# First attention of a two-block kernel: one projection split into bf16 parts that are placed by selection products, and contexts computed by groups of four heads

## The edit

One fp32 projection per batch with the plain weight goes to `PA[:, 0:T]`. ScalarE rounds it to bf16 (`ph`), VectorE subtracts to get the low part (`pl`). Products with a 0/1 selection matrix (`sel`), which contract over 32 partitions each, copy the parts to their rows of the operands for `qs` and `ks` separately, in two halves of four heads; a one-row product adds the mask row for absent keys, as -1 for each present key, with +1 from the bias of ScalarE's copy. ScalarE copies both operands out of PSUM; VectorE's four passes per batch are gone. GpSimd makes a bf16 copy of the mask. The scores of one half of the partitions are now followed by the transposed scores of the other half. The contexts are grouped by four heads that share probabilities of one half of the batch, so that the first group starts within the turn; the rows of `Wo` are reordered on the host accordingly. The order of the work inside the turns of PE, ACT and DVE changes with it. Parts of the diff that only rename semaphores, and those that move the mask's storage, are left out here.

```diff
 LHOT = LPC * P
 
 
-C_ID, C_TRI, C_EV, C_SQ, C_SK, C_ROWS = 0, P, 2 * P, 2 * P + 1, 2 * P + 2, 2 * P + 3
+C_ID, C_TRI, C_EV, C_SEL = 0, P, 2 * P, 2 * P + 1
 HS = 32
+C_ROWS = C_SEL + HS
 ROW_MAX, ROW_MAX_LOW, ROW_ABSENT = 3, 7, 11
 GROUP = P // HS
 RSQRT = 0x5f3759df
...
     c[:, C_ID:C_ID + P] = np.eye(P)
     c[:, C_TRI:C_TRI + P] = p[:, None] < p[None, :]
     r = p % 64
-    c[:, C_SQ] = np.where((p % 4 == 2) | (r == ROW_ABSENT), -1, 0)
-    c[:, C_SK] = np.where(p % 4 == 1, -1, np.where((r == ROW_MAX) | (r == ROW_MAX_LOW), 1, 0))
-    c[:, C_EV] = (r == ROW_MAX) | (r == ROW_MAX_LOW)
+    c[:, C_SEL:C_SEL + HS] = p[:, None] % HS == np.arange(HS)
+    c[:, C_EV] = (r == ROW_MAX) | (r == ROW_MAX_LOW) | (r == ROW_ABSENT)
     c[:, C_ROWS:C_ROWS + SLOTS] = np.arange(SLOTS)
     c[:, C_V] = p % LUT
     c[:, C_G:C_G + LG] = p[:, None] // LUT == np.arange(LG)
...
 
         xall = f32(B, T).rearrange("p (b t) -> p b t", b=B)
         mk = f32(2, T).rearrange("p (b t) -> p b t", b=2)
-        absent = bf(B, T)[0:1].rearrange("p (b t) -> p b t", b=B)
+        present = bf(2, T).rearrange("p (b t) -> p b t", b=2)
         at_c = at[0]
         c_hi = bf(KT, TOK).rearrange("p (k t) -> p k t", k=KT)
         c_lo = bf(KT, TOK).rearrange("p (k t) -> p k t", k=KT)
...
 
 
         wq1 = sb("wq1", [P, P])
-        wq3 = sb("wq3", [P, PAIRS, 2, 16, 4])
+        sel = sb("sel", [P, 2, 2, 2, 16, 4], BF16)
+        ph = sb("ph", [P, T], BF16)
+        pl = sb("pl", [P, T], BF16)
         wo1 = sb("wo1", [P, P])
         lutc = sb("lutc", [P, 2])
         lutw = sb("lutw", [P, 2, LG], BF16)
         nbig = sb("nbig", [P, KT, B])
         xs = part([P, 2, T])
         xm = part([P, 2, T])
-        absent_row = sb("absent_row", [1, P], BF16)
+        minus_row = sb("minus_row", [P, P], BF16)
         qs = part([P, 2, PAIRS * T], BF16)
         ks = part([P, 2, PAIRS * T], BF16)
         nmax = sb("nmax", [P, PAIRS, 2, KT])
...
 
             def load_mask(b, par):
                 if not (isinstance(b, int) and b < 2):
-                    sp.wait_ge(S["xm"], b - 1)
+                    sp.wait_ge(S["present"], b - 1)
                 sp.dma_start(mk[:, par, :], cond[bass.ds(b, 1), :].broadcast_to([P, T])).then_inc(S[f"mk{par}"], 16)
 
             sp.dma_start(xall[:, 0:2], x[0:2].rearrange("b d t -> d b t")).then_inc(S["x"], 16)
             load_mask(0, 0)
-            sp.dma_start(present, cond.rearrange("(o b) t -> o b t", o=1)).then_inc(S["cond"], 16)
             sp.dma_start(wq1[:], wqT).then_inc(S["wq"], 16)
             sp.dma_start(cst[:], consts).then_inc(S["cst"], 16)
             load_mask(1, 1)
...
                 pool.wait_ge(S[f"mk{par}"], 16 * half + 16)
                 nc.gpsimd.tensor_tensor(xm[:, par, :].unsqueeze(1), xall[:, bass.ds(b, 1), :], mk[:, par, :].unsqueeze(1),
                                         ALU.mult).then_inc(S["xm"], 1)
+                nc.gpsimd.tensor_copy(present[:, par, :], mk[:, par, :]).then_inc(S["present"], 1)
 
             def body(i, par, half, before=True, after=True):
                 if after:
...
             pool.wait_ge(S["pq"], 2)
             projected(2, 0, 1)
             pool.wait_ge(S["idxs"], 16)
-            pool.wait_ge(S["absent"], 2)
             for c in range(2):
                 pool.dma_start(spread[:, c, :], hot_rows(c)).then_inc(S[f"hot_first{c}"], 16)
             body(1, 1, 1, before=False)
...
             act.dma_start(lutc[:, 0:1], lut).then_inc(S["lut"], 16)
             act.wait_ge(S["ones"], 2)
             nc.scalar.activation(rden[:, 0:1], wz[:], ACT.Exp).then_inc(S["warm"], 1)
-            act.wait_ge(S["cond"], 16)
-            for o in (slice(0, 2), slice(2, B)):
-                nc.scalar.activation(absent[:, o], present[:, o], ACT.Identity, scale=-1.0, bias=1.0).then_inc(S["absent"], 1)
-
             def fixed():
 
                 act.wait_ge(S["cst"], 16)
 
 
             fixed()
+
+            def high(b):
+                act.wait_ge(S["pp"], b + 1)
+                unless_first(act, S["pq"], 2 * b)
+                nc.scalar.copy(ph[:], PA[:, 0:T]).then_inc(S["ph"], 1)
 
             def stacks(b, par, h):
                 o = slice(h * 512, (h + 1) * 512)
                 act.wait_ge(S["pq"], 2 * b + h + 1)
                 if not (isinstance(b, int) and b < 2):
                     act.wait_ge(S["st"], 8 * (b - 2) + 4 + 4 * h)
-                nc.scalar.activation(ks[:, par, o], PA[:, o], ACT.Identity, bias=cst[:, C_EV:C_EV + 1]).then_inc(S["hi"], 1)
+                both = PA[:].rearrange("p (n k t) -> p n k t", n=2, k=2)
+                nc.scalar.copy(qs[:, par, o].rearrange("p (n t) -> p n t", n=2), both[:, :, 0, :]).then_inc(S["k3"], 1)
+                nc.scalar.activation(ks[:, par, o].rearrange("p (n t) -> p n t", n=2), both[:, :, 1, :], ACT.Identity,
+                                     bias=cst[:, C_EV:C_EV + 1]).then_inc(S["k3"], 1)
 
             def values(b, par):
                 act.wait_ge(S["v"], b + 1)
...
 
             def exps(b, c, s):
                 unless_first(act, S["ctx"], b)
-                act.wait_ge(S["st"], 8 * b + 2 * c + s + 1)
+                act.wait_ge(S["st"], 8 * b + 2 * c + (1 - s) + 1)
                 o = slice(s * 512, (s + 1) * 512)
                 nc.scalar.activation(probs[:, c, o], PC[:, o], ACT.Exp, scale=SCALE0).then_inc(S["ex"], 1)
 
...
                 act.dma_start(spread[:, par, :], hot_rows(c)).then_inc(S[f"hot{par}"], 16)
 
             for b in range(2):
+                high(b)
                 for h in range(2):
                     stacks(b, b, h)
             act.wait_ge(S["ones"], 4)
...
             def body(i, par, before=True, after=True):
                 if before:
                     load_hot(i, par)
-                for c in range(2):
-                    for s in range(2):
-                        exps(i - 1, c, s)
+                if after:
+                    high(i + 1)
+                exps(i - 1, 0, 1)
+                exps(i - 1, 0, 0)
+                values(i - 1, 1 - par)
+                exps(i - 1, 1, 1)
+                exps(i - 1, 1, 0)
                 if after:
                     stacks(i + 1, 1 - par, 0)
+                exps(i - 1, 2, 1)
+                if before:
+                    context_out(i - 2)
                 exps(i - 1, 2, 0)
-                values(i - 1, 1 - par)
-                exps(i - 1, 2, 1)
-                for s in range(2):
-                    exps(i - 1, 3, s)
+                exps(i - 1, 3, 1)
                 if before:
                     looked_up(i - 2)
-                    context_out(i - 2)
+                exps(i - 1, 3, 0)
                 if after:
                     stacks(i + 1, 1 - par, 1)
 
...
                 load_hot(c, c % 2)
             for c in range(4):
                 for s in range(2):
-                    exps(LAST, c, s)
+                    exps(LAST, c, 1 - s)
                 if c == 0:
                     values(LAST, 1)
                 if c == 1:
...
         def _(pe):
             mm = nc.tensor.matmul
 
-            pe.wait_ge(S["wq3"], 4)
-            pe.wait_ge(S["absent_row"], 2)
+            pe.wait_ge(S["sel"], 5)
+            pe.wait_ge(S["minus_row"], 2)
             pe.wait_ge(S["cst"], 16)
             pe.wait_ge(S["init"], 2)
             pe.wait_ge(S["wq"], 16)
 
-            def project(b, par, pr):
-                if pr == 0:
-                    pe.wait_ge(S["xm"], b + 1)
-                if pr % 2 == 0:
-                    unless_first(pe, S["k3"], 2 * b + pr // 2 - 1)
-                if pr == 0 and isinstance(b, int):
-                    pe.wait_ge(S["absent"], 1 if b < 2 else 2)
-                o = slice(pr * T, (pr + 1) * T)
-                mm(PA[:, o], wq3[:, pr].rearrange("p a b c -> p (a b c)"), xm[:, par, :], start=True, stop=False)
-                ins = mm(PA[:, o], absent_row[:], absent[0:1, bass.ds(b, 1), :], start=False, stop=True)
-                if pr % 2:
-                    ins.then_inc(S["pq"], 1)
+            def project(b, par):
+                pe.wait_ge(S["xm"], b + 1)
+                unless_first(pe, S["k3"], 4 * b)
+                mm(PA[:, 0:T], wq1[:], xm[:, par, :], start=True, stop=True).then_inc(S["pp"], 1)
+
+            def place(b, par, h):
+                if h == 0:
+                    pe.wait_ge(S["ph"], b + 1)
+                    pe.wait_ge(S["pl"], b + 1)
+                    pe.wait_ge(S["present"], b + 1)
+                else:
+                    pe.wait_ge(S["k3"], 4 * b + 2)
+
+                def part(k, n, low):
+                    r = slice((2 * h + n) * HS, (2 * h + n + 1) * HS)
+                    return mm(PA[:, n * 512 + k * T:n * 512 + (k + 1) * T], sel[r, k, low].rearrange("p s d g -> p (s d g)"),
+                              (pl if low else ph)[r, :], start=not low, stop=bool(low and not k))
+
+                for k in range(2):
+                    for low in range(2):
```

(178 more changed lines are left out.)

## What the kernel has to compute

```python
def _L0_cond_ref(x, mask, Wq, Wo):
    NH = 8
    NEG = -1e+30
    B, D, T = x.shape
    dk = D // NH
    scale = 1.0 / jnp.sqrt(jnp.asarray(dk, x.dtype))
    xt = jnp.transpose(x, (0, 2, 1))
    q = xt @ Wq.T
    qh = q.reshape(B, T, NH, dk).transpose(0, 2, 1, 3)
    scores = scale * jnp.einsum('bhqd,bhkd->bhqk', qh, qh)
    cmask = mask[:, None, None, :]
    rmask = mask[:, None, :, None]
    logits = (scores * cmask + (1.0 - cmask) * NEG) * rmask
    attn = jax.nn.softmax(logits, axis=-1)
    ctx = jnp.einsum('bhqk,bhkd->bhqd', attn, qh)
    ctx = ctx.transpose(0, 2, 1, 3).reshape(B, T, D)
    out = ctx @ Wo.T
    return jnp.transpose(out, (0, 2, 1))
...
x = x + _L0_ffn_ref(_L0_cond_ref(x, cond_2048, L0_cond_Wq, L0_cond_Wo), ...)
x = x + _L1_ffn_ref(_L1_cond_ref(x, cond_2048[:, None, :], ...), ...)
```

## The kernel as it stood

| stretch (us) | what runs | PE busy | DVE busy | ACT busy | granted clock |
|---|---|---|---|---|---|
| 18 to 60 | first turns of the batch loop | 40.16 | 33.41 | 16.72 | 1.00 |
| 60 to 100 | batch loop | 40.00 | 32.12 | 18.99 | 0.83 |
| 100 to 150 | batch loop | 49.96 | 45.69 | 27.52 | 1.00 |
| 150 to 200 | batch loop | 49.96 | 45.69 | 27.79 | 1.00 |
| 200 to 232 | end of the batch loop | 29.94 | 21.22 | 12.88 | 0.64 |

### Profiler output for the unedited kernel

One profiled execution on the slowest core, in us unless ns is written; L12 is line 12 of the kernel. 1 busy time (PEld: TensorE's weight loads), 2 busy tenths in 40 slices (PEclk: granted clock), 3 DMA queues, 4 the chain that ended last, 5 costly groups with the idle time before them and its releaser, 6 DMA issues.

```text
span 732.3 us, 15228 instructions
## 1 busy us (share of the span) xinstructions
PE 633.2 (86%) x4986; PEld 373.0 (51%) x4987; DVE 448.9 (61%) x990; ACT 313.3 (43%) x546; POOL 119.1 (16%) x145
## 2 busy tenths in 40 slices
PE   5999999999998899999468777776369999999992
PEld 2455555555554555556234444444136566666661
DVE  3788699999966334433389999998613333333330
ACT  3345364546433433234377777776012222222220
POOL 3111112121330100000000000000032323223321
PEclk9999699999966899999799999999579999999996
DMA  8734333434383000000745656553010111111110
GB/s 283 199 92 111 85 90 103 111 92 111 76 182 79 17 1 1 0 0 0 186 137 136 145 136 142 141 137 90 16 44 30 44 36 43 39 37 43 43 30 3
DMA packets 29413, 60.25 MB, mean 82 GB/s; under 512 B 5990, under 2 KB 16648, under 8 KB 26953
## 3 DMA queue, kind: packets, MB, share of 16 engines
q1 hardware_dynamic: 20626, 25.68, 11.9%
q0 software_dynamic: 6432, 18.46, 11.5%
q10 hardware_dynamic: 2328, 15.75, 8.5%
HBM read 58.75 MB, written 7.81 MB: 91 GB/s over the span
## 4 chain that ended last, share of the span: by engine, by line
PE 26%; DVE 13%; issue 7%; ACT 3%; DVEq 1%; DMA 0%; POOL 0%; POOLq 0%; ACTq 0%
PE PA L1090 7%; PE PD L1109 7%; PE PB L1090 7%; PE PC L1098 2%; DVE arena L1425 2%; DVE small L1397 1%; ACT small L652 1%; DVE ms L1351 1%; DVE newt L1319 1%; DVE rs L1325 1%; DVE newt L1322 1%; DVE small L1379 1%; DVE small L1383 1%; PE PD L1078 1%; PE PB L976 1%
## 5 line engine op out<-in xcount | busy, mean ns | idle before, releaser
L525 ACT ACTIVATE probs<-PC 128x512 f32<-128x512 f32 x128 | 75.9, 598 | 98.2 <-PE PC L796 97.1
L1189 DVE TENSOR_REDUCE nmax<-PB 128x2 f32<-128x512 f32 x128 | 85.7, 682 | 20.9 <-PE PB L784 19.2
L1571 DVE TENSOR_TENSOR probs<-PC,probs 128x1024 bf16<-128x1024 f32 x19 | 23.3, 1225 | 80.8 <-ACT probs L728 80.8
L728 ACT CAST probs<-PC 128x1024 bf16<-128x1024 f32 x19 | 19.2, 1012 | 113.7 <-PE PC L1098 113.7
L1090 PE MATMUL PA<-arena,probs 128*128 x228 | 54.1, 388 | 7.1 <-issue 3.8
L767 PE MATMUL PA<-small,wq 128*128 128x256 f32 x128 | 52.8, 499 | 6.6 <-DVE identb L1153 6.6
L1109 PE MATMUL PD<-arena,probs 128*128 x456 | 54.7, 278 | 2.5 <-issue 2.5
L784 PE MATMUL PB<-small 64*128 64x256 bf16 x256 | 52.0, 300 | 3.0 <-DVE nmax L1189 2.5
L796 PE MATMUL PC<-small 64*128 64x256 bf16 x256 | 51.7, 294 | 1.1 <-ACT probs L525 0.8
L1090 PE MATMUL PB<-arena,probs 128*128 x228 | 52.3, 379 | 0.0
L1109 PEld LDWEIGHTS PD<-arena,probs 128*128 128x128 bf16 x456 | 45.0, 99 | 9.2 <-issue 3.3
(11 more groups left out here) (193 smaller groups left out, 1178.2 us busy)
## 6 DMA issues: line engine op xcount, KB each, us to landing
arena<-idx_low ACTq DMA_DIRECT2D x15, 1024.0 KB
wst<-in_w_all SPq DMA_DIRECT2D x48, 256.0 KB, 2.7
arena<-in_w_all POOLq DMA_DIRECT2D x16, 384.0 KB, 6.3
arena<-in_idx_all SPq DMA_DIRECT2D x1, 2176.0 KB, 10.1
arena<-in_cond SPq DMA_DIRECT2D x16, 128.0 KB, 3.6
small<-in_x SPq DMA_DIRECT2D x16, 128.0 KB, 4.0
arena<-idx_low POOLq DMA_DIRECT2D x2, 1024.0 KB, 13.8
tok_r<-rows SPq DMA_DIRECT2D x1, 2048.0 KB, 14.1
```

What stands on the lines that cost most here:

```text
L525: nc.scalar.activation(probs[:, c, o], PC[:, o], ACT.Exp, scale=SCALE0).then_inc(S["ex"], 1)
L1189: v.tensor_reduce(nmax[:, c, s, :], PB[:, s * 512:(s + 1) * 512].rearrange("p (a k) -> p a k", k=T), AX.X, ALU.max, negate=True).then_inc( ...
L1571: v.tensor_tensor(hT_lo, PC[:], hT_hi, ALU.subtract).then_inc(S["hTl"], 1)
```

## Timing with the edit

Run time went down by 3.7%.

The changed kernel takes 703.46 us, the median of ten executions (702.09 to 746.88), against 732.22 us for the kernel before beside it. One execution, the 746.88 us one, ran at a mean granted clock of 0.81 and is left out of the ratio. The ratio is 0.9626, with a 95% interval of 0.9582 to 0.9669: 3.7% faster. The profiled execution has a span of 705.8 us against 732.3.

What follows compares the result with a forecast made beforehand. TensorE, busy throughout a 12.77 us batch, and VectorE, 11.68, were taken as limits; TensorE work falling to about 11.3, plus stalls, gave 11.8 per batch, 0.95 saved times about 14.5, 14 us: 713 us, range 702 to 724.

Steps and rivals of the forecast that it cites:

- the sum: Batch loop: the forecast's reckoning of engine work, giving 11.8 us per batch, 0.95 saved, times about 14.5 batches, 14 us.
- its first term: TensorE in the batch loop: four fp32 projections, 3.36 us, become one of about 0.65 plus twenty bf16 products.
- The placement products overlap; twenty cost about 1.3 us: TensorE, per batch: twenty 256-column bf16 products cost 2.1 us in series, about 1.3 if neighbours on different row groups overlap.
- Scores and transposed scores on opposite halves give "a little": TensorE, per batch: work a little less than about 11.3 us where these products use opposite halves; no separate size given.
- Two operand copies on ScalarE stall TensorE by 0.5 to 1 us: ScalarE, each half batch: 1.4 us of copies precede the exponential freeing the next transposed-score bank; TensorE loses some 0.5 to 1.
- Early maxima still wait behind VectorE's normalisation: VectorE in the batch loop: the early maxima still wait behind normalisation; no size given.
- 11.8 us per turn, a saving of 14 us in all: Batch loop: 11.8 us per batch against 12.77, 0.95 saved, times about 14.5 batches, 14 us.
- Start and drain change by under 2 us: Before and after the batch loop: start and drain should change by under 2 us.
- The way to a slower kernel: Batch loop: strongest slower case, 13.4 us per batch and about 737 us in all; chance of slower 0.10.
- The mechanism named first: Batch loop: placements run in series and ScalarE's copies stall TensorE twice per batch, 13.4 us per batch, about 737 in all.
- The one named beside it: TensorE: a longer spell at its slow pace would also make the kernel slower; no separate size given.

## Review

### Why the prediction was right in direction and too small

The main cause of the 3.7% (732.22 to 703.46 us) is that the turn of the batch loop became shorter, from 12.74 to 11.25 us at full clock, because TensorE's work in it fell from 12.7 to 10.2 us and VectorE's from 11.7 to 10.0. Two parts of the change take about the same from TensorE. One fp32 projection with bf16 placement products takes 1.9 us per turn where four fp32 projections took 3.3, and scores next to transposed scores of the opposite half of the partitions take 3.0 us where they took 4.4, as two products run at once. The whole times say the same: with the pairing undone and the contexts back at the end of the turn the kernel took 718.0 us, and the kernel before with the pairing alone took 715.9, both against 732.7; with both parts, and the contexts at the end of the turn, it took 699.4.

The projection also relieves VectorE, the second limit. When only TensorE was relieved, by the pairing alone in the kernel before, its work fell 1.3 us and the turn 0.8, and new waits for VectorE's maxima took the rest. That VectorE's relief alone would do little was not tried. Nor was the change's new order of work inside the turn: it is part of the 718.0 us kernel, whose trace shows that 0.6 of the 1.85 us that its full-clock turn is shorter than before come from scores and transposed scores that the order alone made neighbours.

The forecast of 713 us in a range of 702 to 724 holds the measured 703.46 only just, and with some luck: it was reckoned from 727.44 us, and the kernel before took 732.22 beside the change. What was saved is 28.8 us, twice the 14 of the sum. By direction and by its first term the sum was right; the terms below say where it was not.

- **The placement products overlap; twenty cost about 1.3 us.** Right: ten took 0.65 us (105.91 to 106.56 us), twice per turn. With the remaining projection, 0.63 us, that is 1.4 us less than the four projections before, the saving that the sum had. The Trainium skill says of such products in "TensorE: Matmul & The Clock Gate", section "The mechanism", that each tile of the array can hold its own weights and that tiles of different row groups overlap. This trace agrees for pairs of 32 rows, and for pairs of 64 rows (scores and transposed scores start 0.01 us apart).

- **Scores and transposed scores on opposite halves give "a little".** This is the term that was mis-sized: the sum put it at nothing. Four products take 0.33 us with it and 0.54 without, and over a turn all of them take 3.0 us instead of 4.4. Alone, in the kernel before, it cut TensorE's work by 1.3 us per turn and the time from 732.66 to 715.92 us. On top of the other parts it shortens the full-clock turn by only 0.25 to 0.45 us, but the kernel with all but the pairing took 736.5 us, 33 us more than with it, since seven of its fifteen turns ran at granted clocks of 0.50 to 0.71.

- **Two operand copies on ScalarE stall TensorE by 0.5 to 1 us.** Wrong. The exponential that stands behind the copies does not free the bank of the next transposed-score product but of the one after it: such a product needs the exponential of two steps back. The trace shows no such wait beside the copies (they run from 106.67 to 107.84 us, and both score products of the next step start at 107.53). ScalarE's only regular hold on TensorE is some 0.4 us ahead of the second contexts (1.8 us in five turns).

- **Early maxima still wait behind VectorE's normalisation.** Right: TensorE waits 0.4 to 0.5 us for the second maximum in each turn, 105.20 us in the timeline being one place.

- **11.8 us per turn, a saving of 14 us in all.** Too small a saving: the turn is 11.25 us, and the span 26.5 us shorter. TensorE is busy for 10.2 us where the sum said 11.3, and the difference is the scores' overlap above. And fifteen shorter turns at full clock make only 22.4 us of the 32.4 saved in the loop; the other 10 us lie in the remaining turns, most of them at lower clocks, which cost less in the profile of the changed kernel than in that of the kernel before. The sum had no term for that, and no run shows it to be a merit of the change.

- **Start and drain change by under 2 us.** Wrong by a few microseconds. The first full turn begins 3.0 us later, because the chain at the start is longer: the selection matrix waits for the constants, and projection, high part, low part, placement and two copies follow one another. From the last turn's pass that adds the maxima to the end the kernel takes 3.0 us longer (501.6 against 498.6), and the cause of that stays open: the kernel before with the pairing alone took 501.5 us there too.

- **Nothing was said of GpSimd**, and this is where 0.6 us per turn went. GpSimd starts its two passes when the second placement ends. With one group of contexts moved into the turn, that moment coincides with VectorE's small copies of the maxima, whose time rises from 0.23 to 0.78 us and from 0.21 to 0.44, and TensorE's next weight load waits 0.8 us for them. With GpSimd's passes run elsewhere the copies were back at 0.23 and 0.21 us and the turn at 10.61 us. The changed kernel shows it by itself too: two of its turns near the end, in which no batch is left to be masked, take 10.53 and 10.55 us. The early contexts, then, gained nothing here; with them put back to the end of the turn the kernel took 699.4 us, against 703.5, and its turn was 10.6 us.

- **The way to a slower kernel.** The mechanism named first, placements in series with two stalls, did not occur. The one named beside it, a longer spell at TensorE's slow pace, is real: it is what made the kernel without the pairing (736.5 us) slower than before.

What stays open is what makes the granted clock fall. The kernel before had three of fifteen turns at 0.61 to 0.65, and the changed kernel three at 0.67 to 0.79. With pairing and early contexts both undone there were eight at 0.75 to 0.85, with pairing and late contexts none, and with GpSimd's passes moved five at 0.68 to 0.74. TensorE was busy 97 to 99% of a full-clock turn in the first of these three, 95% in each of the other two, and 100% in the kernel before, so busy time by itself doesn't order them. These counts are of one profiled execution each, but the mean clocks of the others lie with them: 0.90 to 0.92 with both parts undone, 0.934 to 0.950 with pairing and late contexts.

### What to carry to other kernels

When two engines are both near the length of a turn, look for a change that relieves both; relief of the first alone ends at the second. Products on disjoint row groups should be made neighbours in the instruction order, across different stages too, and this is worth a term of its own in the sum. Moving a piece of work earlier takes away the cover it gave to a chain at its old place, so ask which chain ran beside it, and which engine's passes now fall together.

### What the hardware showed that was not expected

GpSimd slows VectorE's small copies. A 128x16 VectorE pass with two inputs from SBUF took 0.78 us (from 99.88 us) while a GpSimd pass ran from 99.84 to 100.58, and 0.23 without it. The Trainium skill states in "SBUF — State Buffer", section "SBUF: two separate sides", that a VectorE pass with two SBUF inputs and a GpSimd pass that reads SBUF need the same port pair, which the first of them locks for its whole instruction, so that the other waits. This trace agrees: the GpSimd pass starts first, at 99.84 us, and the VectorE pass ends at 100.66 us, 0.08 us after the GpSimd pass does.

A lower granted clock can cost more than the work that a reordering saves. Without the pairing a turn went from 11.68 us at clock 1.00 to 18.95 us at 0.50, the same instructions in both. Over the fifteen turns the pairing was worth 0.4 us a turn at full clock and 34.7 us in sum (212.21 against 177.49, one profiled execution each; the medians of all lie 33 us apart).
